# A new plan for the order of all engines in an eight-core gated cross-attention, node-graph and expert kernel

## The edit

All constants of the plan are replaced, and four costs in its model; no function changes. The list of copies made by VectorE grows from 30 to 39 entries: 3 leave of 512 columns (`kx`, two `qx`), and among those that come are four `otc`, three `xT`, three `xq`. `X_BY_ACT` goes from 10 to 9 entries. The modelled latency of a query's read (`qr`) goes from 2.3 to 2.9 us, of a tile's keys (`kr`) from 2.9 to 3.2, of an edge's load (`load_f`) from 4.6 to 2.2. `TURNS`, the priority of the units, and `LIFT`, a table of some 500 offsets, are new.

```diff
 BY_DVE = [
-    ('ctxT', 'F', 0, 0), ('ctxT', 'F', 0, 1), ('ctxT', 'F', 0, 2), ('ctxT', 'F', 0, 3), ('ctxT', 'F', 1, 0), ('ctxT', 'F', 2, 3), ('ctxT', 'F', 4, 0),
-    ('ctxT', 'F', 5, 0), ('kx', 'F', 0, 1, 0), ('mT', 'F', 0, 3, 0), ('mT', 'F', 1, 0, 0), ('mT', 'F', 1, 1, 0), ('mT', 'F', 1, 2, 0),
-    ('mT', 'F', 2, 0, 0), ('mT', 'F', 2, 2, 0), ('mT', 'F', 5, 0, 1), ('otc', 'F', 0, 0), ('otc', 'F', 0, 2), ('otc', 'F', 1, 0), ('otc', 'F', 1, 1),
-    ('otc', 'F', 2, 2), ('otc', 'X', 0, 0), ('otc', 'X', 0, 1), ('prep', 1), ('prepB',), ('qx', 'F', 1, 1, 1), ('qx', 'F', 4, 0, 0), ('vb', 2),
-    ('xT', 'F', 0), ('xq', 1, 0),
+    ('ctxT', 'F', 0, 2), ('ctxT', 'F', 1, 0), ('ctxT', 'F', 2, 0), ('ctxT', 'F', 4, 0), ('ctxT', 'F', 5, 0), ('ctxT', 'X', 0, 1), ('ctxT', 'X', 0, 2),
+    ('ctxT', 'X', 0, 3), ('mT', 'F', 0, 2, 0), ('mT', 'F', 0, 3, 0), ('mT', 'F', 1, 0, 0), ('mT', 'F', 1, 1, 0), ('mT', 'F', 2, 0, 0),
+    ('mT', 'F', 2, 2, 0), ('mT', 'F', 4, 0, 0), ('mT', 'F', 5, 0, 1), ('otc', 'F', 0, 0), ('otc', 'F', 0, 1), ('otc', 'F', 0, 2), ('otc', 'F', 1, 1),
+    ('otc', 'F', 1, 2), ('otc', 'F', 2, 2), ('otc', 'F', 2, 3), ('otc', 'F', 4, 0), ('otc', 'X', 0, 0), ('otc', 'X', 0, 1), ('otc', 'X', 0, 3),
+    ('prep', 1), ('prep', 5), ('prepB',), ('vb', 1), ('xT', 'F', 0), ('xT', 'F', 1), ('xT', 'F', 2), ('xT', 'F', 3), ('xq', 0, 0), ('xq', 0, 1),
+    ('xq', 0, 3), ('xq', 1, 0),
 ]
...
-X_BY_ACT = [(0, 0, 0), (0, 0, 1), (0, 1, 0), (0, 1, 2), (0, 1, 3), (0, 2, 0), (0, 3, 0), (0, 3, 3), (1, 0, 0), (1, 0, 1)]
+X_BY_ACT = [(0, 0, 0), (0, 0, 1), (0, 1, 1), (0, 1, 3), (0, 2, 2), (0, 3, 2), (0, 3, 3), (1, 0, 0), (1, 0, 1)]
...
-                work[('kw',) + k], work[('kr',) + k] = [('SP', 1.4, 1.4), dma(2.0, 2.8) if w > 128 else dma(.6, 1.4)], [('SP', .4, .4), dma(4.4, 5.3) if w > 128 else dma(1.3, 2.9)]
+                work[('kw',) + k], work[('kr',) + k] = [('SP', 1.4, 1.4), dma(2.0, 2.8) if w > 128 else dma(.6, 1.4)], [('SP', .4, .4), dma(4.4, 5.3) if w > 128 else dma(1.3, 3.2)]
     for c in range(NN):
-        work['load_f', c] = [('SP', .9, .9), dma(1.25, 4.6)]
+        work['load_f', c] = [('SP', .9, .9), dma(1.25, 2.2)]
...
-            work['qw', 'F', c, t], work['qr', 'F', c, t] = [('SP', 1.4, 1.4), dma(.6, 1.35)], [('SP', .4, .4), dma(.8, 2.3)]
+            work['qw', 'F', c, t], work['qr', 'F', c, t] = [('SP', 1.4, 1.4), dma(.6, 1.35)], [('SP', .4, .4), dma(.8, 2.9)]
...
 TURNS = [
-    ('F', 2, 0), ('F', 4, 0), ('F', 2, 1), ('F', 5, 0), ('F', 1, 1), ('X', 0, 0), ('F', 1, 3), ('X', 0, 3), ('F', 0, 2), ('F', 2, 3), ('F', 0, 0),
-    ('X', 0, 1), ('F', 1, 2), ('X', 1, 0), ('F', 0, 3), ('F', 2, 2), ('X', 0, 2), ('F', 1, 0), ('F', 3, 0), ('F', 0, 1),
+    ('F', 0, 3), ('F', 1, 2), ('F', 4, 0), ('F', 2, 0), ('X', 0, 1), ('F', 0, 0), ('X', 0, 0), ('F', 3, 0), ('F', 1, 3), ('F', 0, 1), ('F', 2, 2),
+    ('F', 1, 0), ('F', 2, 1), ('X', 0, 2), ('X', 1, 0), ('F', 0, 2), ('F', 5, 0), ('F', 2, 3), ('F', 1, 1), ('X', 0, 3),
 ]
 LIFT = {
...
```

More of the change, by code:

```diff
@@ L440 @@
 LIFT = {
[12 rows of a table removed]
-    'load_f 1': -37.2, 'load_f 2': 2.5, 'load_f 3': -81.2, 'load_f 4': -13.8, 'load_f 5': -8.6, 'load_moe': -5.5, 'load_moe ': 173.0,
[3 rows of a table removed]
-    'load_sel': -40.9, 'load_sel ': -2.2, 'load_sel K': 12.4, 'load_sel Q': -8.9, 'load_sel R': -2.8, 'load_sel_e': -1.8, 'load_sel_e ': -54.1,
[15 rows of a table removed]
-    'prep F5': 4.8, 'prepB': -51.7, 'prepB ': 30.3, 'prepT': 4.4, 'prepb': 3.7, 'prepb 0': -21.9, 'prepb 5': -15.2, 'prepb F0': -3.7, 'prepb F5': -3.7,
[23 rows of a table removed]
[12 rows of a table added]
+    'load_f 0': 6.0, 'load_f 1': -0.5, 'load_f 2': 8.5, 'load_f 3': -22.5, 'load_f 4': 52.3, 'load_f 5': -7.5, 'load_moe': -6.7, 'load_moe ': 8.4,
[3 rows of a table added]
+    'load_moe 9': -4.6, 'load_sel': -47.8, 'load_sel ': -6.6, 'load_sel K': -69.0, 'load_sel Q': 9.1, 'load_sel R': 64.9, 'load_sel_e': -7.0,
[16 rows of a table added]
+    'prepB': 13.0, 'prepB ': 47.0, 'prepT': 35.9, 'prepT ': 5.2, 'prepb': 14.2, 'prepb 0': 29.7, 'prepb 5': 2.6, 'prepb F0': 2.6, 'prepb F5': 7.1,
[23 rows of a table added]
 }
```

## What the kernel has to compute

```python
x = x + tanh(g_xattn[0]) * L0_xattn(layernorm(x), ctx_768, ...)      # 16 heads, 77 keys
x = x + tanh(g_ffn[0])   * L0_ffn(layernorm(x), ...)                 # six nodes, below
x = x + tanh(g_xattn[1]) * L1_xattn(layernorm(x), ctx_768, ...)
x = x + tanh(g_ffn[1])   * L1_ffn(layernorm(x), ...)                 # 64 experts, top 8, and a shared one

# L0_ffn
for c in range(6):
    nsrc = min(c + 1, 5); snode = c - nsrc
    q = ew[c, 0] * (nodes[c - 1] @ We[eq] + be[eq])
    k = ew[c, 1] * (nodes[snode] @ We[ek] + be[ek])
    v = ew[c, 2] * (nodes[snode + nsrc // 2] @ We[ev] + be[ev])
    o = mha(q, k, v, Wq[c], Wk[c], Wv[c], Wo[c])                     # 8 heads of 16
    nodes[c] = act_w[c] * o + q
    lind += nsrc
out = layernorm(nodes[5], ln_g, ln_b)
```

## Where the time went without the edit

| | |
|---|---|
| median of 3 runs | 238.08 us (237.52 to 238.9) |
| profiled execution | 239.43 us |
| its span, slowest core (core 0), granted clock | 237.7 us, 0.986 |
| spans of the other cores | 230.0 to 236.9 us |
| idle time of TensorE, 60 to 180 us, core 0 | 4.8 us (120 - 29.40 - 28.89 - 27.52 - 29.42) |
| one context copy on ScalarE, 128x256 | 391 ns |

### Its profile

How to read it: one execution, slowest core, us unless ns; L and a number is a source line. 1 busy time by engine, 2 the same in 40 slices (tenths; PEclk the granted TensorE clock), 3 DMA queues, 4 the chain that set the end, 5 groups by cost and what they waited for, 6 DMA issues and landing times. The chain is left out here.

```text
span 237.7 us, 7497 instructions; the slowest of 8 cores (230.0 to 237.7 us)
## 1 busy us (share of the span) xinstructions
PE 218.8 (92%) x2828; PEld 176.6 (74%) x2828; DVE 159.5 (67%) x412; ACT 134.1 (56%) x300; POOL 60.7 (26%) x107
## 2 busy tenths in 40 slices
PE   6999499899999999999899997999999889989996
PEld 5787397797888857666587764776877677779995
DVE  4875536678979799799924496999549144256472
ACT  3499733444868652853888474969853606243300
POOL 5610225883602452520711840000000020000000
PEclk9999769999999999999999999999999999999999
DMA  5797911472769758777169358500160000000000
GB/s 88 173 199 118 391 47 30 107 169 65 182 160 275 166 168 183 146 232 211 34 187 239 93 176 209 172 3 0 30 243 3 0 3 0 3 0 3 0 0 15
DMA packets 24979, 26.86 MB, mean 113 GB/s; under 512 B 13248, under 2 KB 19136, under 8 KB 24320
## 3 DMA queue, kind: packets, MB, share of 16 engines
q1 hardware_dynamic: 24832, 26.25, 43.3%
q10 hardware_dynamic: 112, 0.13, 0.2%
HBM read 20.02 MB, written 6.36 MB: 111 GB/s over the span
## 5 line engine op out<-in xcount | busy, mean ns | idle before, releaser
L1283 ACT ACTIVATE pt<-bank 128x512 f32<-128x512 f32 x112 | 57.9, 617 | 6.0 <-PE bank L1016 5.8
L1508 DVE TENSOR_REDUCE nm<-bank 128x1 f32<-128x512 f32 x88 | 55.5, 682 | 2.5 <-PE bank L990 2.3
L1016 PE MATMUL bank<-qaf,kaf 112*128 112x128 bf16 x480 | 33.5, 219 | 1.0 <-issue 0.3
L1016 PEld LDWEIGHTS bank<-qaf,kaf 112*128 112x128 bf16 x480 | 28.6, 97 | 6.3 <-issue 2.8
L1034 PE MATMUL bank<-pt,vf 128*32 128x128 f32 x896 | 30.5, 276 | 0.3 <-ACT pt L1283 0.3
L990 PE MATMUL bank<-kaf,qaf 96*128 96x512 bf16 x88 | 24.8, 380 | 1.9 <-issue 1.4
L1034 PEld LDWEIGHTS bank<-pt,vf 128*32 128x32 f32 x896 | 22.7, 109 | 4.3 <-issue 1.2
L1675 POOL TENSOR_TENSOR rstd<-ve,neghalf 128x1 f32<-128x1 f32 x11 | 6.1, 552 | 67.8 <-DVE ve L1337 54.8
L890 PE MATMUL bank<-q_consts 128*128 128x128 f32 x136 | 21.8, 288 | 0.4 <-DMA q_consts<-in_q_consts 0.4
L1511 DVE TENSOR_REDUCE ft<-bank 128x4 f32<-128x512 f32 x32 | 20.2, 683 | 2.3 <-PE bank L996 2.2
L1536 DVE RECIPROCAL rec<-bank 128x8 f32<-128x8 f32 (+1 forms) x20 | 4.4, 220 | 24.2 <-PE bank L1041 23.7
(11 more groups left out here) (192 smaller groups left out, 409.4 us busy)
## 6 DMA issues: line engine op xcount, KB each, us to landing
kaf<-k_parts SPq DMA_DIRECT2D x5, 768.0 KB, 6.1
edge<-in_f_edges SPq DMA_DIRECT2D x6, 384.0 KB, 14.7
wg<-in_moe_gate SPq DMA_DIRECT2D x8, 256.0 KB, 5.1
wu<-in_moe_up SPq DMA_DIRECT2D x8, 256.0 KB, 5.7
edge<-in_moe_down SPq DMA_DIRECT2D x8, 256.0 KB, 4.6
qaf<-q_parts SPq DMA_DIRECT2D x10, 192.0 KB, 4.3
k_parts<-kp SPq DMA_DIRECT2D x5, 384.0 KB, 3.1
k_parts<-kp SPq DMA_DIRECT2D x5, 256.0 KB, 3.7
```

Of the source, the lines that this page charges most:

```text
L1016: last = pe.matmul(bank[:, P * r:P * r + P], kk[0:KROWS, h, P * kt:P * kt + P], q[0:KROWS, h, :], start=True, stop=True)
L1283: act.activation(pt(s_)[:, :, :], bank[:, :].rearrange("p (a t) -> p a t", a=4), ACT.Exp, scale=float(DH[kind]) ** -0.5).then_inc(sems['ex ...
L1508: dve.tensor_reduce(m[:, h:h + 1], bank[:], AX.X, ALU.max, negate=True).then_inc(sems[read(s_)], 1)
```

## Timing with the edit

The kernel now needs 5.0% more time.

| | before | after |
|---|---|---|
| median of 4 runs, same chip | 238.15 us | 250.38 us (249.62 to 252.98) |
| ratio, with its 95% interval | | 1.050 [1.0454, 1.0546] |
| profiled execution | 239.43 us | 249.62 us |
| spans of the cores | 230.0 to 237.7 us | 238.1 to 247.8 us |
| granted clock by core | 1.00 on five, 0.986 to 0.993 on three | 0.979 to 0.993, 1.00 on none |

Medians here are over all executions, but a program on all 8 cores has a second, slower state in some of them, and the ratios compare only the fast ones (after the change 249.62 and 250.61 us of the four).

The account below looks back on a forecast made before the run. TensorE was taken as the bound, busy 218.8 of 237.7 us on the slowest core. The sum was 238.1 - 2.0 (better spacing) + 0.9 (early blocking) = 237.0 us, range 232.8 to 241.5.

Parts of the forecast that it names:

- TensorE bounds, and its idle time is what can change: Whole kernel, slowest core: TensorE busy 218.8 of 237.7 us, no TensorE work added; only the 19 us idle can pay.
- The moved copies, 2 to 3 us, are off the path: Copies going from ScalarE to VectorE: some 2 to 3 us against over 70 us of slack on either engine.
- The transfers decide that, and the change leaves the bytes and their early issue alone.: Loss at 24 to 36 us, where GpSimd waits 13.2 us for node weights: transfers set it, bytes and early issue unchanged.
- 1.5 to 2.5 us won back from 36 to 210 us by better spacing.: From 36 to 210 us: attention units stand further behind their query reads, modelled at 2.9 instead of 2.3 us; 1.5 to 2.5 us gained.
- 0.9 us lost to early blocking of GpSimd: GpSimd's early queue: edge load modelled at 2.2 instead of 4.6 us, so it may block earlier; 0.9 us lost.
- The closing stage stays: Closing stage from 210 us: order kept, 25.3 us of work in 28, nothing to win.
- The rival: GpSimd's edge scaling stands earlier, norms and splits wait, hole at 24 us grows by 3.4 us: 241.5 us; slower given 0.33.

## Looking back

### Why the prediction was wrong

The kernel went from 238.15 to 250.38 us, ratio 1.050 [1.0454, 1.0546]; forecast were 237.0 us and a range up to 241.5 us. The main cause is that the new plan leaves TensorE without useful work for 17.1 us between 36 and 165 us, against 7.0 us before; a late first load is the other. The late load is shown by experiments both ways; of the lost work in the middle the place is shown and the cause is not.

**The first edge arrives late.** The new `LIFT` puts the loads of the selections K and Q, 576 KB each, ahead of the first node's edge on SyncE's queue. The edge's issue moves from 7.09 to 8.29 us, which looks like nothing, but its data come behind 1,152 KB: on core 0 the first product on it starts at 21.6 us instead of 14.2 us. TensorE takes its list in order, and the model of the plan holds that product ready at 14.5 us with either order of the loads, so nothing else was placed there. TensorE waited 6.1 us, and the granted clock was then 0.80 from 12 to 24 us and 0.54 from 24 to 30 us, of which 1.00 stands for 2.4 GHz and 0.5 for the lower level of 1.2 GHz. With those nine loads alone put back, the new kernel took 245.4 us, ratio 1.036 [1.029, 1.044], and the clock was 1.00 there; with the new order of loads alone, the old kernel took 244.8 us, ratio 1.029 [1.021, 1.037]. Part of it is the clock, about a point by the ratios: with 24 idle products in the wait the product of that core started about as late (21.4 us), the clock stayed at 1.00 and the ratio was 1.040 [1.032, 1.047], an interval that overlaps a little with that of the new kernel. The Trainium skill says of this, in "DMA: Bandwidth & Descriptors", section "Queues, rings and completion order", that each DMA engine consumes the descriptors of a queue's ring in order; the trace agrees, with 7.4 us more to the first product for 1.2 us more to the issue. And in "TensorE: Matmul & The Clock Gate", section "What's actually happening", that a gate passes part of the clock's pulses by how busy the array has lately been; the trace agrees, with 0.54 after a wait of 6.1 us.

**The new plan leaves TensorE less to do from 36 to 165 us.** This is the main part of the outcome: 3.6 of the 5.0 points stay when the old loads are put back. Counted the other way, with the old plan first given the new loads (1.029), it is 2.1 points; the two causes do not simply add up. On core 1, at clock 1.00 in both profiles, the span is 230.0 us before and 237.5 us with the new plan and the old loads. Idle time and idle products of TensorE from 36 to 165 us are 7.0 us before and 17.1 us after, of it 9.4 against 3.2 us from 36 to 75 us, where node 0's attention starts, and 5.0 against 0.5 us from 135 to 165 us. The chain at node 0's start shows the delay. The maxima of its first tile are folded together (L1524 before, L1528 in the new plan), and the first exponentials follow. VectorE on core 1 before, eight maxima ahead of the fold:

```profile
42.50 1.89 DVE L1511 TENSOR_REDUCE ft<-bank 128x4 f32<-128x512 f32 x3 [1.32 <-PE bank L996]
44.61 1.29 DVE L1511 TENSOR_REDUCE ft<-bank 128x4 f32<-128x512 f32 x2 [0.22 <-PE bank L996]
...
45.88 2.08 DVE L1511 TENSOR_REDUCE ft<-bank 128x4 f32<-128x512 f32 x3
48.16 0.21 DVE L1524 TENSOR_REDUCE nm<-ft 128x8 f32<-128x32 f32 x1 [0.19 <-DVE ft L1511]
```

and with the new plan and the old loads, eleven maxima ahead of it, as three of other tiles' scores stand in VectorE's list before the fold:

```profile
45.66 0.69 DVE L1515 TENSOR_REDUCE ft<-bank 128x4 f32<-128x512 f32 x1
46.56 5.67 DVE L1515 TENSOR_REDUCE ft<-bank 128x4 f32<-128x512 f32 x9 [0.21 <-PE bank L1000]
52.51 0.69 DVE L1515 TENSOR_REDUCE ft<-bank 128x4 f32<-128x512 f32 x1 [0.28 <-PE bank L1000]
53.12 0.20 DVE L1528 TENSOR_REDUCE nm<-ft 128x8 f32<-128x32 f32 x1
```

ScalarE's first exponentials of node 0, on the same core, before and then with the new plan (the second view ends at 60 us and counts six of eight):

```profile
53.22 4.03 ACT L1283 ACTIVATE pt<-bank 128x512 f32<-128x512 f32 x8 [0.21 <-PE bank L1016]
```

```profile
57.58 3.04 ACT L1287 ACTIVATE pt<-bank 128x512 f32<-128x512 f32 x6 [0.56 <-PE bank L1020]
```

The fold is 5.0 us later and the exponentials 4.4 us. Of the 5.0 us, 3.2 us are there at the first maximum already (45.66 against 42.50 us), because TensorE starts the first of these scores as much later (45.24 against 42.08 us); the rest comes between it and the fold. The speed of VectorE is not the reason: with half of each maximum's columns left out in both plans, a maximum took 0.42 instead of 0.68 us and the first exponentials still came at 57.53 and 53.49 us, on core 4. What is left is the order of TensorE's scores and of the steps that feed them; which of those steps make the delay was not found.

Why the plan loses the rest could not be settled either. Without the 27 idle products of the middle the ratio was 1.041 [1.035, 1.046], so they do not take the time. With half of each maximum's columns left out the two plans were still 3.0% apart (1.022 and 0.993 of the unchanged kernel), and on cores at clock 1.00 the median spans 5.2 us apart instead of 6.7, so the maxima are a part at most. With both edits together the new plan's ratio was 1.030 [1.022, 1.038]. Four edge steps moved back among the scores gave 1.062 [1.053, 1.071] through a new wait for banks, which decides nothing. Other steps of the lists, on ScalarE, GpSimd and the transfers, were not tried.

Point by point:

- *TensorE bounds, and its idle time is what can change.* Right, but only the gain was looked for: idle time and idle products grew.
- *The moved copies, 2 to 3 us, are off the path.* The size was too small: on core 1, at clock 1.00, VectorE's busy time grew by 5.4 us (159.1 to 164.4) and ScalarE's fell by 2.5. That they are off the path was not tried by itself, but from 36 to 165 us VectorE's busy time hardly changed (103.3 and 103.7 us).
- *"The transfers decide that, and the change leaves the bytes and their early issue alone."* Wrong. The bytes are the same, but the nine early loads keep the order that the scheduler gives them among themselves, and `LIFT` has an offset for each. Putting that order back took 1.4 points off in the new plan; giving it to the old plan cost 2.9.
- *"1.5 to 2.5 us won back from 36 to 210 us by better spacing."* Wrong in sign: from 36 to 165 us there are 10 us more without useful work. This is the step that failed most. It took the larger modelled latency of reads as better spacing for all, on an argument and not on a row; the median read of a query did land sooner (3.2 against 4.3 us on the two pages), which won nothing that shows.
- *0.9 us lost to early blocking of GpSimd.* Not measured by itself; the early loss came by the late load, and the load order was worth 1.4 to 2.9 points, 3.3 to 6.9 us.
- *The closing stage stays.* Right: 20.2 against 20.4 us without useful work from 165 us to the end.
- *The rival: edge scaling blocks GpSimd, the hole at 24 us grows, 241.5 us.* The hole and the lower clock came, but through the load of the edge itself; on core 0 GpSimd's wait for the first node's weights, which travel behind that edge, grew from 3.1 to 10.4 us, while its wait for the second node's load fell from 13.2 to 3.5 us. The rival's time was 9 us short as well.

### What to carry to other kernels

When an in-order plan is replaced, list the first transfers of each queue in their new order with their bytes, and ask which product first needs the last of them: a shift of 1.2 us at issue was 7 us at the first product. A plan's gain cannot be read from its model where the model has fixed times that do not follow the order. But its forecast waits can be read before any run: this builder puts idle products only there, 27 in the middle of the new plan against 12 in the old. Judge TensorE's busy time without its idle products, stretch by stretch, on a core whose clock is 1.00 in both profiles.

### What the hardware showed that was not expected

Idle products in a long wait held the clock: 24 of them (5.5 us) ahead of the late product kept it at 1.00 on core 0, where it had been 0.80 and 0.54, and the ratio went from 1.050 to 1.040. On cores whose wait was shorter they delayed the product behind them, by 3.6 us on core 7. In the middle of the plans they neither cost nor saved much. Taking 27 of them out of the new plan let the cores fall to 0.965 to 0.993 and shortened nothing (1.036 and 1.041, with overlapping intervals). In the old plan, with 12 of them and few waits, taking them out gave 0.996 [0.993, 0.999] although the clocks fell to between 0.971 and 0.993: there the lower clock cost less than the idle products.
